# Order of the output matmuls and split of the threshold step between VectorE and GpSimd, in a gated group-norm kernel

**Trace summary.** How to read it: one execution, slowest core, us unless ns; L and a number is a source line. 1 busy time by engine, 2 the same in 40 slices (tenths; PEclk the granted TensorE clock), 3 DMA queues, 4 the chain that set the end, 5 groups by cost and what they waited for, 6 DMA issues and landing times.

```text
span 251.7 us, 2856 instructions; the slowest of 8 cores (241.2 to 251.7 us)
## 1 busy us (share of the span) xinstructions
PE 190.7 (76%) x1060; PEld 101.2 (40%) x1060; DVE 189.5 (75%) x251; ACT 106.2 (42%) x84; POOL 102.4 (41%) x101
## 2 busy tenths in 40 slices
PE   0665566647777999999949959895888787978950
PEld 0332233325444555554425526333435353544410
DVE  0587788884865999999956995793587788787980
ACT  2000000000045444444433652667376877778671
POOL 0000000000029764443624501936958777977630
PEclk9999999996599988888869976887588888888885
DMA  7999999999994449999999874444448565765577
GB/s 218 289 318 348 329 353 341 351 323 349 346 332 163 167 120 316 324 299 310 286 290 351 235 310 167 168 167 167 167 169 333 219 279 210 297 262 238 247 294 292
DMA packets 10621, 67.61 MB, mean 269 GB/s; under 512 B 1264, under 2 KB 1264, under 8 KB 2928
## 3 DMA queue, kind: packets, MB, share of 16 engines
q1 hardware_dynamic: 10320, 67.11, 75.8%
q10 hardware_dynamic: 288, 0.32, 0.5%
HBM read 33.88 MB, written 33.55 MB: 268 GB/s over the span
## 4 chain that ended last, share of the span: by engine, by line
DMA 29%; DVE 26%; PE 25%; ACT 9%; issue 6%; POOL 2%; SPq 1%; ACTq 0%; DVEq 0%
DMA ring<-x 29%; DVE ring L477 16%; PE ps_s L576 9%; PE ps_w L592 8%; DVE bn L409 7%; PE ps_f L535 4%; ACT dcomp L356 4%; ACT ring L369 3%; DVE dcomp L462 2%; PE ps_w L535 1%; PE ps_h L551 1%; POOL maskb L306 1%; ACT dcomp L361 1%; POOL small L299 1%; PE ps_h L553 1%
## 5 line engine op out<-in xcount | busy, mean ns | idle before, releaser
L477 DVE SCALAR_TENSOR_TENSOR ring<-ring,small,ps_w 128x1024 f32<-128x1024 f32 x63 | 78.3, 1276 | 25.5 <-PE ps_w L592 25.4
L409 DVE BATCH_NORM_STATS2 bn<-ring 128x6 f32<-128x512 f32 x128 | 80.2, 688 | 20.5 <-DMA ring<-x 20.3
L369 ACT ACTIVATE ring<-ring,small 128x2048 f32<-128x2048 f32 x30 | 60.1, 2002 | 54.9 <-DVE ring L477 54.9
L592 PE MATMUL ps_w<-dcomp,wout 64*128 64x512 f32 x256 | 75.1, 704 | 3.0 <-DVE ring L477 1.2
L306 POOL TENSOR_SCALAR maskb<-dcomp,par 128x512 bf16<-128x512 f32 x32 | 50.2, 1570 | 32.0 <-ACT dcomp L356 30.8
L576 PE MATMUL ps_s<-gates,wide 64*128 64x256 f32 x256 | 43.1, 461 | 13.8 <-ACT dcomp L356 9.8
L535 PE MATMUL ps_w<-ring,par 128*64 128x256 f32 x256 | 33.4, 406 | 26.3 <-DMA ring<-x 19.1
L576 PEld LDWEIGHTS ps_s<-gates,wide 64*128 64x128 f32 x256 | 27.8, 219 | 38.2 <-issue 28.1
L356 ACT ACTIVATE dcomp<-ps_s,par 128x1024 f32<-128x1024 f32 x31 | 36.9, 1191 | 13.9 <-PE ps_s L576 13.9
L535 PE MATMUL ps_f<-ring,par 128*64 128x256 f32 x256 | 36.9, 442 | 7.0 <-DMA ring<-x 6.9
L592 PEld LDWEIGHTS ps_w<-dcomp,wout 64*128 64x128 f32 x256 | 29.9, 219 | 26.0 <-issue 22.3
(11 more groups left out here) (39 smaller groups left out, 31.4 us busy)
## 6 DMA issues: line engine op xcount, KB each, us to landing
ring<-x SPq DMA_DIRECT2D x30, 1024.0 KB, 12.3
out<-ring SPq DMA_DIRECT2D x30, 1024.0 KB, 4.1
ring<-x SPq DMA_DIRECT2D x4, 512.0 KB, 11.4
out<-ring SPq DMA_DIRECT2D x3, 512.0 KB, 3.3
out<-ring SPq DMA_DIRECT2D x2, 256.0 KB, 4.6
par<-packed ACTq DMA_DIRECT2D x1, 283.5 KB, 10.6
par<-packed ACTq DMA_DIRECT2D x1, 32.0 KB, 6.4
```

Of the source, the lines that this page charges most:

```text
L369: nc.scalar.activation(chunk(g), chunk(g), ACT.Identity, bias=bias).then_inc(out_ready, 1)
L409: last = nc.vector.bn_stats(bn[:, row:row + 2].rearrange("p r m -> p (r m)"), ring[:, g % RING, k, 2 * j:2 * j + 2].rearrange("p r f -> p ...
L477: nc.vector.scalar_tensor_tensor(out=xs, in0=xs, scalar=m, in1=ps_w[:, n], op0=ALU.subtract, op1=ALU.mult).then_inc(scaled, 1)
L592: last = nc.tensor.matmul(ps_w[:, n, k], wout[rows, b], dcomp[rows, g % COPIES, n], start=True, stop=True)
```

**Old kernel.**

- time, median of 3 runs: 252.43 us (251.19 to 256.52)
- time of the profiled execution: 253.55 us
- its span, slowest core (core 3): 251.7 us; the cores 241.2 to 251.7
- mean granted TensorE clock: 0.852 on die 0, 0.947 on die 1
- busy, slowest core: PE 190.7 us, DVE 189.5, ACT 106.2, POOL 102.4
- chain that ended last: DMA 29%, DVE 26%, PE 25%, ACT 9%, issue 6%, POOL 2%

**Task.**

```python
# x: (16, 64, 256, 256) f32
def _gn(v, G=32, eps=1e-5): ...                     # group norm, two channels a group
def _se_branch(z, w1, b1, w2, b2):
    h = relu(einsum('bcl,oc->bol', z, w1) + b1)     # 64 -> 16 channels
    return sigmoid(einsum('bol,co->bcl', h, w2) + b2)

f = _gn(x)
zt = _se_branch(mean(f, axis=2), ...)               # gate over columns
zf = _se_branch(mean(f, axis=3), ...)               # gate over rows
out = zf[:, :, :, None] * zt[:, :, None, :]
out = einsum('bctf,oc->botf', out, wf) + bf         # one map S per image
dcomp = where(out > THRESHOLDS, out, 0.0)           # 23 thresholds
out = einsum('bktf,ck->bctf', dcomp, wf2) + bf2     # 23 -> 64 channels
x = x + out * f
```

**Patch.** VectorE no longer does the whole threshold of piece 0. It compares both pieces of a chunk with the thresholds in one operation, into a bf16 mask with two buffers; chunks 0 and 1 are compared ahead of the output loop, and chunk g+2 after both halves of `scale` of chunk g. GpSimd only multiplies, one operation for each piece, in place in `dcomp`. TensorE issues the first half of `gain` of chunk g ahead of the spreading of chunk g+2, the second half behind it. Each half of `gain` now waits for GpSimd's multiply of its piece. The way S is made is the same.

```diff
-        maskb = sb("maskb", [P, BANK], BF16)
+        maskb = sb("maskb", [P, MASKS, PIECES, BANK], BF16)      # MASKS = 2
@@ gpsimd
             def compress(g):
-                d = dcomp[:, g % COPIES, PIECES - 1, :]
-                pool.wait_ge(copied, copies(g, PIECES - 1))
-                if g:
-                    pool.wait_ge(compared_p, g)
-                nc.gpsimd.tensor_scalar(maskb[:, :], d, thr, None, ALU.is_gt).then_inc(masked, 1)
                 pool.wait_ge(masked, g + 1)
-                nc.gpsimd.tensor_tensor(d, d, maskb[:, :], ALU.mult).then_inc(compared_p, 1)
+                for n in range(PIECES):
+                    d = dcomp[:, g % COPIES, n]
+                    nc.gpsimd.tensor_tensor(d, d, maskb[:, g % MASKS, n], ALU.mult).then_inc(compared, 1)
@@ vector
-            def compress(g):
-                dve.wait_ge(copied, copies(g, 0))
-                d = dcomp[:, g % COPIES, 0, :]
-                nc.vector.scalar_tensor_tensor(out=d, in0=d, scalar=thr, in1=d,
-                                               op0=ALU.is_gt, op1=ALU.mult).then_inc(compared_v, 1)
+            def compare(g):
+                dve.wait_ge(copied, copies(g, PIECES - 1))
+                if g >= MASKS:
+                    dve.wait_ge(compared, PIECES * (g - MASKS + 1))
+                nc.vector.tensor_scalar(maskb[:, g % MASKS], dcomp[:, g % COPIES], thr, None, ALU.is_gt).then_inc(masked, 1)
@@ vector, output loop
-            compress(0)
+            compare(0)
+            compare(1)
             for g in range(B * CH):
-                if g == CH - 1:
-                    for n in range(PIECES):
-                        scale(g, n)
-                    compress(g + 1)
-                    continue
-                if g + 1 < B * CH:
-                    compress(g + 1)
                 scale(g, 0)
...
                 scale(g, 1)
+                if g + 2 < B * CH:
+                    compare(g + 2)
                 if g < len(UNITS):
                     units(UNITS[g])
@@ tensor
-                if n == 0:
-                    pe.wait_ge(compared_v, g + 1)
-                else:
-                    pe.wait_ge(compared_p, g + 1)
+                pe.wait_ge(compared, q + 1)
@@ tensor, output loop
-                if g + 2 < B * CH and g + 2 != CH:
-                    spread_s(g + 2)
                 if g == CH:
                     pe.wait_ge(wout_done, 2 * WOUT)
                 gain(g, 0)
+                if g + 2 < B * CH and g + 2 != CH:
+                    spread_s(g + 2)
```

More of the change, by code:

```diff
@@ L48 @@
 COPIES = 3
+MASKS = 2
 FOLD = 0
@@ L187, in build @@
         copied = sem("copied")
-        compared_v = sem("compared_v")
         masked = sem("masked")
-        compared_p = sem("compared_p")
+        compared = sem("compared")
         gain_done = sem("gain_done")
```

**Outcome.** Change in run time: -5.0%.

| | before | after |
|---|---|---|
| median of the runs | 253.03 us (251.19 to 256.52, 4 runs) | 238.93 us (237.73 to 240.91, 4 runs) |
| ratio to before, 95% interval | | 0.950, 0.935 to 0.965 |
| span of the slowest core, profiled | 251.7 us | 239.1 us |
| TensorE clock of the two dies, profiled execution | 0.852 and 0.947 | 0.939 and 0.956 |

The kernel became about 5% faster. The ratio compares only runs in which the chip was in its faster state, so it is not the quotient of the two medians (0.944). The next rows are of the kernel after, on its slowest core: first the chain that ended last (start, us, what), which answers to the earlier trace rows.

The account below looks back on a forecast made before the run. It took VectorE, then the DMA queues, to bound image 0's output, and a loop of waits after 172 us. It summed 252.4 - 7 - 1.5 + 1 = 243, plus 1.5 for the clock: 244.5 us, range 240 to 251.

Parts of the forecast that it names:

- the prediction's reading of the loop: After 172 us: no engine full, a loop of waits takes some 8.18 us for two chunks; the change cuts it.
- the turn to image 1's outputs: At the turn: may lose 1 us, since VectorE now waits at a compare with scales behind it.
- The pace of the output part: After 172 us: 3.65 us a chunk, with some loss, against 4.09 before.
- the new floor: Output part: TensorE's own work, 21.13 us over 6.1 chunks, 3.46 us a chunk at a clock of 0.81.
- The estimate of the comparison: VectorE, output part: a compare of 1024 columns takes 0.7 to 1.2 us, replacing 0.83 us.
- VectorE's own estimate: Output part: 2.48 us of scales plus the compare, 3.2 to 3.7 us a chunk in all.
- the forecast of 7 us for this part: Output part: 3.65 us a chunk against 4.09 saves 7 us over some 16 chunks.
- The clock, put at a loss of 1.5 us: TensorE: 1.5 us added for a clock that may fall with a denser TensorE.
- The part with the loads: Load part: VectorE's rate stays; earlier gains and a slightly shorter round from load to load; 1.5 us counted.
- The outputs did start sooner: Part with the loads: earlier gains start the outputs about 1 us sooner.

**Why the prediction had the direction right and the size too small.**

**The main cause.** In the kernel before, the output part was bound by a loop of waits and not by an engine: both scales of a chunk, ScalarE's mean, ScalarE's copy of S, TensorE's spreading of S and the first half of the gain followed each other, 8.18 us for two chunks (4.09 a chunk) on the slowest core. The spreading stood ahead of the first gain on TensorE and waited for ScalarE. Putting the first gain ahead of the spreading takes one of the two scales out of the loop: at a granted clock of 1.00 two chunks took 7.78 us before and 6.59 after, and a scale takes 1.28. With that order alone the kernel took 243.5 us, 0.961 of before (0.951 to 0.971). With everything of the change but the order it took 256.3 us, 1.010 of before (1.002 to 1.018). With all parts it took 238.9 us, 0.950 of before (0.935 to 0.965). So the order is the main cause, and the prediction's reading of the loop was right.

**The second cause, given no share of its own in the prediction.** With the order alone a chunk took 3.60 us, of which VectorE was busy all the time: two scales and a threshold that had grown from 0.75 to 1.21 us, running beside GpSimd's multiply and widening. With the comparison of both pieces on VectorE in 0.76 us a chunk took 3.30 us, and the part from the widening of image 1's gates to the end fell from 70.8 to 67.1 us (medians of the eight cores), against 78.8 before the change. The division pays only once one scale is out of the loop: without the new order the same part took 81.1 us.

**Where the gain lies.** The times below are read from the starts of VectorE's scales in the trace of each kernel, as means of the eight cores, so that they add up. The start is the widening of image 1's gates; chunks 16 to 31 are those of image 1.

| kernel | widening to first scale of chunk 16 | chunks 16 to 29 | from chunk 30 to the end |
|---|---|---|---|
| before | 11.5 us | 53.9 us | 13.3 us |
| after | 8.0 us | 46.1 us | 12.9 us |
| the order alone | 8.8 us | 49.6 us | 13.0 us |
| all but the order | 10.1 us | 57.9 us | 13.1 us |
| as after, comparison one chunk ahead | 11.4 us | 47.5 us | 13.5 us |

Of the 11.7 us between the first two rows, 7.8 lie in the 14 chunks, 3.5 at the turn to image 1 and 0.4 at the end.

**The step that failed most: the turn to image 1's outputs.** The prediction put it at a cost of 1 us, since VectorE now waits at a comparison with scales behind it. VectorE did wait there, 1.31 us, but the turn became 3.5 us shorter, 4.5 us off the forecast. Before the change the first gain of chunk 15 stood behind the spreading of chunk 17, and VectorE waited 3.45 us for it. These are the first scales of chunks 15 and 16 in the kernel before, on core 0, where the widening started at 173.08 us and the clock was 1.00:

```profile
178.26 2.47 DVE L477 SCALAR_TENSOR_TENSOR ring<-ring,small,ps_w 128x1024 f32<-128x1024 f32 x2 [3.45 <-PE ps_w L592]
182.82 1.28 DVE L477 SCALAR_TENSOR_TENSOR ring<-ring,small,ps_w 128x1024 f32<-128x1024 f32 x1 [0.60 <-PE ps_w L592]
```

That is 9.7 us from the widening to chunk 16. After the change core 0 started the same two scales at 176.71 and 180.09 us with the widening at 173.00, which is 7.1 us at the same clock. The order gives most of this, as it alone has 8.8 us. The lead of two chunks, which causes the wait of 1.31 us, is worth more than it costs: with the comparison only one chunk ahead, and all else as changed, the kernel took 245.4 us, 0.970 of before (0.961 to 0.979), TensorE waited 3.77 us for the first gain of image 1, and the chunks from 18 on kept 3.30 us.

**The pace of the output part: 3.65 us a chunk forecast, 3.30 measured.** The prediction took TensorE's busy time, 3.46 us a chunk, as the new floor and added some loss. That time was measured at a granted clock of 0.81. After the change TensorE ran at 1.00 on all eight cores from 184 to 224 us, and 23.46 us busy of 25 at 3.30 us a chunk is 3.10 us a chunk. The estimate of the comparison, 0.7 to 1.2 us, held: 0.76 to 0.77 us; the low end of VectorE's own estimate, 3.2 us, would have been the better floor. That the forecast of 7 us for this part came near the measured 7.8 is in part luck. The step was put at 0.44 us on each of 16 chunks. Measured as a mean of the cores, it was 0.56 us on 14 chunks: the pace after was lower than forecast, but so was the pace before, 3.85 us, since only two of the eight cores ran at the 4.09 of the slowest and the other six at 3.89.

**The sum.** The prediction gave 244.5 us, with a range of 240 to 251. Its terms, 252.4 - 7 - 1.5 + 1, make 244.9 and not the 243 that it states, so with the 1.5 us for the clock they lead to 246.4 and not to 244.5. The slip brought the forecast nearer to the measured 238.9 by luck.

**The clock, put at a loss of 1.5 us.** The prediction added this for a clock that may fall when TensorE has more to do. It did not fall. These rows are of the stretch from 176 to 224 us, first two cores of the kernel before, then one of them in the kernel after (the clock is the third number from the end):

```profile
core 0: us, PE busy (x) PEld busy (x) DVE busy (x) ACT busy (x) POOL busy (x), PEclk, DMA share, GB/s
176.00:224.00 48.00, 35.58 (x202) 20.68 (x204) 37.73 (x36) 37.14 (x25) 41.62 (x39) 1.00 0.62 255
core 3: us, PE busy (x) PEld busy (x) DVE busy (x) ACT busy (x) POOL busy (x), PEclk, DMA share, GB/s
176.00:224.00 48.00, 40.82 (x184) 22.52 (x182) 36.50 (x34) 34.16 (x23) 36.68 (x35) 0.78 0.59 240
```

```profile
core 3: us, PE busy (x) PEld busy (x) DVE busy (x) ACT busy (x) POOL busy (x), PEclk, DMA share, GB/s
176.00:224.00 48.00, 44.10 (x224) 21.13 (x224) 45.65 (x44) 43.83 (x30) 37.09 (x41) 1.00 0.77 315
```

A clock of 0.78 over a stretch is a mean of the two levels, 1.2 and 2.4 GHz, and 1.00 is the upper one throughout. The clock is the smaller part of the gain, and the kernel before shows how much: its core 0, already at 1.00, still had the loop. Its chain that ended last:

```profile
201.60 2.48 DVE ring L477 x2
...
204.10 1.21 ACT ring L369
205.31 0.70 issue
206.01 1.20 ACT dcomp L356
...
207.35 1.13 PE ps_s L576 x8
208.48 0.87 PE ps_w L592 x4
209.35 0.03 issue
209.38 2.48 DVE ring L477 x2
```

Two chunks took 7.78 us there, 3.89 a chunk. Of the 0.79 us that a chunk gained on the slowest core, from 4.09 to 3.30, the clock is 0.20 and the loop 0.59. On the cores that ran at 1.00 the turn became 2.6 us shorter (9.7 to 7.1) and the 14 chunks 7.2 (53.3 to 46.1), against 3.5 and 7.8 over all cores, so an estimate of the clock's part is 1.5 of the 11.7 us. Even this belongs to the profiled execution of the kernel before, whose die 0 had a mean clock of 0.852: in 13 later runs of the same kernel, with a median of 253.8 us, the cores had 0.92 to 0.97, 0.946 in the mean, and after the change the mean of four runs was 0.952. The Trainium skill (TensorE: Matmul & The Clock Gate, HAM oscillation) tells of matmul kernels whose waits for data throw TensorE back to the low level again and again. The runs agree only weakly: with everything but the new order, where the longer loop is back, the mean clock was 0.931 in ten runs. But core 0 waited as core 3 did and kept 1.00, so what picks the level is left open here.

**The part with the loads: no gain, where 1.5 us were counted.** The widening of image 1's gates started at 169.7 us in the median of the cores, before the change at 169.8. The outputs did start sooner, as the prediction said: from the widening of image 0's gates to the first scale it took 6.8 us on every core, before the change 8.9 in the mean (7.9 to 11.0), and with the order alone 6.8 as well. But from there to the first scale of chunk 14 it took 88.9 us instead of 87.7, while VectorE was busy 19.68 of 20 us from 100 to 120 us and the DMA share was 0.99. With the order alone the same stretch took 86.9 us, and with the comparison one chunk ahead 87.0. The cores of one execution differ here by 4 to 7 us, so what took the gain back is not shown.

**What stays open.** The loop with one scale, 6.59 us for two chunks, covers the chain after the change without a gap. VectorE was busy 38.4 of 40 us on the slowest core from 184 to 224 us, and waited up to 0.20 us for a gain in every second chunk; ScalarE's copy and mean with 1.19 + 2.00 = 3.19 us a chunk are near as well. This speaks for the loop as what still holds the pace, but it was not tried. Nor was it tried why the division without the new order costs 1%.

**What to carry to other kernels.**

When no engine is full, read the loop of waits in the chain and look for an operation that is ready but stands in its engine's list behind one that waits; moving it cost nothing here and gave 3.9%. Count how many operations a new order takes out of the loop, for the loop may stay: here it went from 7.78 to 6.59 us for two chunks, which is one scale. Take the new floor from every engine's own work at the clock that is to be had, not from busy time measured at a reduced clock, and the old pace from all cores, not from the slowest alone. Look at the turns between stages apart from the steady part: the order was worth some 3 us at one turn, and one chunk more of lead changed no steady chunk and was worth some 5 us from the turn to the end.

**What the runs showed of the hardware.**

Two things were not expected. First, what slowed a VectorE operation with both inputs in SBUF was not GpSimd's work as such. The threshold on 512 columns took 0.74 us (median of 58) with GpSimd idle, and 0.76 us (median of 142, 0.73 to 1.17) beside GpSimd's comparison, both over the eight cores of the kernel before. One threshold of core 0, wholly within a comparison on GpSimd:

```profile
192.20 1.57 POOL L306 TENSOR_SCALAR maskb<-dcomp,par 128x512 bf16<-128x512 f32 x1
192.99 0.74 DVE L462 SCALAR_TENSOR_TENSOR dcomp<-dcomp,par 128x512 f32<-128x512 f32 x1
```

With the new order alone it fell beside GpSimd's multiply and the widening behind it, and took 1.28 us (median of 95), while the widening took 0.86 instead of 0.40 us. VectorE's operation with one input in PSUM kept 1.27 us beside any GpSimd work.

Second, a comparison of 1024 f32 columns in SBUF into bf16, with one tensor input, took 0.76 us, no longer than the operation with two inputs on half as many columns. The Trainium skill (VectorE: DVE Perf Modes, The perf-mode tier table) has `tensor_scalar` on fp32 in SBUF run at 2x and `tensor_tensor` at 1x. The comparison is a `tensor_scalar`; the threshold is a `scalar_tensor_tensor`, and if it is counted with `tensor_tensor`, as it also reads two tensors, the two durations agree with that.
